# Reordering row 0's way to its attention and the boundary between rows in a fused adaLN transformer block

**Profiler page.** How to read it: one execution, slowest core, us unless ns; L and a number is a source line. 1 busy time by engine, 2 the same in 40 slices (tenths; PEclk the granted TensorE clock), 3 DMA queues, 4 the chain that set the end, 5 groups by cost and what they waited for, 6 DMA issues and landing times.

```text
span 749.3 us, 14252 instructions
## 1 busy us (share of the span) xinstructions
PE 652.2 (87%) x5640; PEld 436.0 (58%) x5640; DVE 410.3 (55%) x617; ACT 321.6 (43%) x472; POOL 193.5 (26%) x268
## 2 busy tenths in 40 slices
PE   4860899899899899899899899899899999878996
PEld 2740356666686365566686356566686466636672
DVE  1562456367745556367845656367745555346554
ACT  3341245626534145635634235626534244425441
POOL 2032575103201464102301474103201476000000
PEclk9585599999999699999999899999999799997997
DMA  8245010002402010001402010002402100000000
GB/s 334 77 151 141 20 59 3 2 1 57 114 1 56 30 58 3 2 1 46 124 0 55 31 58 3 2 1 54 116 1 56 57 2 2 1 1 1 1 0 29
DMA packets 16475, 32.77 MB, mean 44 GB/s; under 512 B 5280, under 2 KB 5920, under 8 KB 16160
## 3 DMA queue, kind: packets, MB, share of 16 engines
q1 hardware_dynamic: 14880, 28.74, 12.9%
q0 software_dynamic: 1536, 3.15, 1.6%
HBM read 12.99 MB, written 2.10 MB: 20 GB/s over the span
## 4 chain that ended last, share of the span: by engine, by line
PE 67%; DVE 9%; SPq 8%; ACT 7%; issue 5%; DMA 3%; DVEq 0%; POOL 0%; ACTq 0%; POOLq 0%
PE bank L1229 8%; PE bank L1401 7%; SPq L390 7%; PE bank L1336 7%; PE bank L1231 7%; PE bank L1230 7%; PE bank L1465 4%; PE bank L1353 3%; PE bank L1379 3%; PE bank L1545 3%; PE bank L1363 3%; PE bank L1547 2%; PE bank L1546 2%; PE bank L1251 2%; PE bank L1600 2%
## 5 line engine op out<-in xcount | busy, mean ns | idle before, releaser
L970 DVE TENSOR_REDUCE arena<-bank 128x8 f32<-128x1024 f32 x64 | 78.1, 1223 | 86.4 <-PE bank L1353 86.2
L1336 PE MATMUL bank<-mask 128*128 128x512 bf16 x256 | 85.1, 417 | 29.6 <-POOL k_wide L500 26.0
L1229 PE MATMUL bank<-n_hi,w_lo 128*128 128x512 f32 x200 | 87.1, 435 | 11.2 <-DVE n_lo L1025 6.0
L1161 DVE TENSOR_TENSOR arena<-arena,bank 128x512 f32<-128x512 f32 (+1 forms) x72 | 49.1, 687 | 82.8 <-ACT arena L755 82.4
L755 ACT ACTIVATE arena<-bank 128x512 f32<-128x512 f32 (+1 forms) x72 | 42.5, 596 | 102.4 <-PE bank L1547 53.2
L1230 PE MATMUL bank<-n_lo,w_hi 128*128 128x512 f32 x200 | 80.9, 404 | 0.0
L1231 PE MATMUL bank<-n_hi,w_hi 128*128 128x512 f32 x200 | 80.8, 404 | 0.0
L705 ACT ACTIVATE tile_f<-bank 128x1024 f32<-128x1024 f32 x64 | 64.2, 1022 | 38.3 <-PE bank L1379 38.2
L500 POOL TENSOR_TENSOR k_wide<-n_lo,head_of 128x512 fp32r<-128x512 f32 x32 | 33.0, 1036 | 155.9 <-PE bank L1547 142.3
L689 ACT CAST q_st<-bank 4x512 fp32r<-4x512 f32 x32 | 18.5, 578 | 116.1 <-PE bank L1363 116.1
L520 POOL TENSOR_SCALAR arena_r<-q_st,const 100x512 fp32r<-100x512 f32 x96 | 64.8, 690 | 0.2
(11 more groups left out here) (157 smaller groups left out, 1238.4 us busy)
## 6 DMA issues: line engine op xcount, KB each, us to landing
q_st<-arena_r SPq DMA_DIRECT2D x96, 64.0 KB, 2.0
k_st<-arena_r SPq DMA_DIRECT2D x48, 64.0 KB, 2.9
k_st<-arena_r POOLq DMA_DIRECT2D x48, 64.0 KB, 2.7
h_next<-in_x SPq DMA_DIRECT2D x4, 512.0 KB, 3.8
tile_f<-in_x SPq DMA_DIRECT2D x4, 512.0 KB, 4.9
out<-arena SPq DMA_DIRECT2D x4, 512.0 KB, 2.7
arena<-in_wmod SPq DMA_DIRECT2D x1, 1536.0 KB, 10.1
n_hi<-q_st SPq DMA_DIRECT2D x24, 64.0 KB, 2.0
```

The source lines that it names most:

```text
L970: nc.vector.tensor_reduce(neg_max[:, 2 * a:2 * a + 2, MROW:KS], slot(("s1", n)).rearrange("p a (h s) -> p a h s", s=P), AX_X, ALU.max, neg ...
L1161: nc.vector.tensor_tensor(pair_tmp[n % 2][0:width], silu_out[n % 2][0:width], up, ALU.mult)\
L1229: nc.tensor.matmul(to, wl[rows, w_cols], ah[rows], start=start, stop=False)
L1336: nc.tensor.matmul(to, mask[:, 0, :], mask[:, which:which + 1, :].broadcast_to([P, GH, P]), start=True, stop=False)
```

**Starting point.**

| | before |
|---|---|
| time, median of 3 runs | 748.44 us (746.32 to 748.56) |
| profiled execution, own time | 751.13 us |
| its span | 749.3 us |
| mean granted TensorE clock | 0.923 |
| TensorE matmul busy | 652.2 us (87%) |
| VectorE / ScalarE / GpSimd busy | 410.3 / 321.6 / 193.5 us |
| chain that ended last | PE 67%, DVE 9%, SPq 8%, ACT 7%, issue 5%, DMA 3% |

**Reference program.**

```python
mod = (silu(c) @ wmod).reshape(B, 6, 1, -1)
sa, ca, ga, sb, cb, gb = ...                       # ga, gb kept at least 0.25 from zero
h = layernorm(x) * (1 + ca) + sa
x = x + ga * attn_ref(h)                           # rmsnorm, qkv, rope, blockwise softmax, w_o, gated MLP
h = layernorm(x) * (1 + cb) + sb
x = x + gb * ffn_ref(h)                            # gate/up/down + low-rank experts, top 2 of 8
```

**Change tried.** Row 0's loads all go out at once, into regions that are empty then (two staging regions move to the halves of q's and k's stacks that are needed last); the constants and the modulation weights are loaded in two parts; the table for Sqrt is loaded early; weight splitting is spread over gaps, one piece of it on GpSimd; row 0's high parts are copied by ScalarE; and matmuls of the modulation take 32 columns of weights. At a row boundary the first two units' scores and the first transposed maxima move ahead of the last projection, with two PSUM slots for them, and GpSimd's value spread goes first.

```diff
-CHUNK_WIDTHS = [TAIL + KT * 3 * D] + 4 * [4 * S]
-CHUNK_WIDTHS += [SPLIT_COLS - sum(CHUNK_WIDTHS)]
+CHUNK_WIDTHS = [TAIL + KT * 3 * D] + 3 * [4 * S]
+CHUNK_WIDTHS += [SPLIT_COLS - sum(CHUNK_WIDTHS) - 2 * S, 2 * S]
+LATE_CHUNK = 4
...
+        with nc.sbuf_tensor("k_f", [P, HEADS // GH, S], F32) as k_f:
+            pass
         k_st = sb("k_st", [P, HEADS // GH, S], F32R)
...
-        neg_max = arena[:, 9, :].rearrange("p (g c) -> p g c", c=P)
+        neg_max = sb("neg_max", [P, GQ, P])
...
-            tile_f[:, 8:12, :], tile_f[:, 12:16, :], tile_f[:, 0:4, :], arena[:, 6:10, :], arena[:, 0:4, :],
-            tile_f[:, 6:8, :])]
+            tile_f[:, 8:12, :], tile_f[:, 12:16, :], q_st[:, 4:8, :].bitcast(F32), k_f[:, 4:8, :],
+            arena[:, 0:4, :], tile_f[:, 6:8, :])]
...
-        for u in range(AHEAD):
-            fills += [("s1", 2 * u), ("s1", 2 * u + 1), ("t", u)]
+        fills = [("s1", 0), ("s1", 1), ("t", 0), ("s1", 2), ("s1", 3), ("t", 1)]
+        slot_of = dict(zip(fills, (0, 1, 0, 1, 0, 1)))
...
 # SyncE
-            sp.dma_start(const[:], consts).then_inc(const_loaded.sem, 16)
-            sp.dma_start(wm, wmod).then_inc(wmod_loaded.sem, 16)
-            for c in (0, 1, 2, 5):
+            sp.dma_start(const[:, FIRST_CONST:], consts[:, FIRST_CONST:]).then_inc(const_loaded.sem, 16)
+            sp.dma_start(wm_parts[0][:, :, front_cols], wm_parts[1][:, :, front_cols]).then_inc(wmod_loaded[0].sem, 16)
+            load_chunk(0)
+            sp.dma_start(const[:, 0:FIRST_CONST], consts[:, 0:FIRST_CONST]).then_inc(trig_loaded.sem, 16)
+            sp.dma_start(mask[:], masks).then_inc(mask_loaded.sem, 16)
+            sp.dma_start(wm_parts[0][:, :, other_cols], wm_parts[1][:, :, other_cols]).then_inc(wmod_loaded[1].sem, 16)
+            for c in (1, 5, 3, 2):
                 load_chunk(c)
-            sp.wait_ge(mod_ready.sem, 2)
-            load_chunk(3)
...
-                    for i in range(4):
-                        highs_back(i, row, 1)
+                    for i in (1, 0, 3, 2):
+                        highs_back(i)
...
-            stack(0, 0)
-            sp.wait_ge(v_proj.sem, v_proj.count(0, 2))
-            for i in range(4):
-                sp.wait_ge(rope_hi.sem, rope_hi.count(0, i + 1))
-                highs_back(i, 0, 0)
+            stack_tile(sp, 0, 0, 0)
+            stack_tile(sp, 0, 1, 0)
+            sp.wait_ge(chunk_lo[2].sem, 1)
+            stack_tile(sp, 0, 2, 0)
...
 # GpSimd: first_units, and before the loop
-                if ahead:
-                    pool.wait_ge(gu_ready.sem, gu_ready.count(row, FT * VARIANTS))
+                spread_values(row, 0, ahead)
                 for u in range(2):
                     spread_keys(row, u, ahead)
-                spread_values(row, 0, ahead)
...
+            pool.wait_ge(chunk_hi[1].sem, 1)
+            nc.gpsimd.tensor_tensor(w_lo[:, cols], stages[1][:, 0:width], w_hi[:, cols].bitcast(F32), ALU.subtract)\
+                .then_inc(chunk_lo[1].sem, 1)
             for i in range(4):
                 rope_cos(0, i, 0)
-            stack_tile(nc.gpsimd, 0, 3, 0)
-            pool.wait_ge(chunk_lo.sem, len(CHUNKS))
+            pool.wait_ge(chunk_lo[5].sem, 1)
             first_units(0, 0)
+            pool.wait_ge(chunk_lo[3].sem, 1)
+            stack_tile(nc.gpsimd, 0, 3, 0)
...
 # ScalarE
+            nc.scalar.preload_act_table(ACT.Sqrt)
+            def high_parts(i):
+                half, is_k = i // 2, i % 2
+                nc.scalar.copy((k_high if is_k else q_high)[:, half, :], rope_hl[i][0].bitcast(F32))\
+                    .then_inc(high_back[i].sem, GQ * 16)
...
+                if not ahead:
+                    copy_v(row, 1, ahead)
+                    act.wait_ge(rope_hi.sem, rope_hi.count(row, 3))
+                    high_parts(0)
+                    high_parts(1)
                 rope_high(row, 3, ahead)
...
-            chunk_highs(range(EARLY_CHUNKS))
+            chunk_high(0)
             front_squares(0, 1, 0)
             deviation(front, 0, 1, 0)
+            chunk_high(1)
+            chunk_high(5)
             front_projections(0, 0)
-            chunk_highs(range(EARLY_CHUNKS, len(CHUNKS)))
+            high_parts(2)
+            high_parts(3)
+            for c in (3, 2, LATE_CHUNK):
+                chunk_high(c)
...
 # VectorE
-                    dve.wait_ge(z_steps.sem, z_steps.count(row, 2))
-                    unit_max(row, 0, 1)
+                    unit_max(row, 1, 1)      # and unit_max(row, 0, 1) ahead of the two z products
...
-            inverse(front, 0, 0, 0)
-            chunk_lows(range(EARLY_CHUNKS))
             front_columns()
             front_modulation(0, 0)
+            inverse(front, 0, 0, 0)
             front_scale(0, 0)
+            chunk_low(0)
             inverse(front, 0, 1, 0)
             front_rms(0, 0)
+            chunk_low(5)
+            other_columns()
             front_rope(0, 0)
-            other_columns()
-            chunk_lows(range(EARLY_CHUNKS, len(CHUNKS)))
+            chunk_low(3)
             unit_max(0, 0, 0)
+            chunk_low(2)
+            unit_max(0, 1, 0)
+            chunk_low(LATE_CHUNK)
...
 # TensorE: end of a row, and before the loop
+                if not is_last:
+                    pe.wait_ge(ff_prod.sem, ff_prod.count(row, FF_STEPS.index((FT - 2, 2)) + 1))
+                    scores_for_max(row, 0, 1)
                 down(FT - 1, 0)
+                if not is_last:
+                    pe.wait_ge(ff_prod.sem, ff_prod.count(row, len(FF_STEPS)))
+                    scores_for_max(row, 1, 1)
                 down(FT - 1, 1)
                 down(FT - 1, 2)
                 if not is_last:
-                    scores_for_max(row, 0, 1)
-                    scores_for_max(row, 1, 1)
+                    second_scores_for_max(row, 1)    # max_transposed(0), then scores 2 and 3
                 pe.wait_ge(z_steps.sem, z_steps.count(row, 3))
...
-                        last = nc.tensor.matmul(mod_ps(where)[:, c, :],
-                                                wm[:, kt * 6 * D + c * P:kt * 6 * D + (c + 1) * P],
+                        for r in range(0, P, 32):
+                            at = kt * 6 * D + c * P + r
+                            last = nc.tensor.matmul(mod_ps(where)[r:r + 32, c, :], wm[:, at:at + 32],
...
+            modulate(range(2 * KT), 0)
             mean_squares(front, 0, 0, 0)
-            modulate(range(2 * KT), 0)
             spread_rstd(front, 0, 0, 0)
```

More of the change, by code:

```diff
@@ L247, in adaln_kernel @@
         small_loaded = signal("small_loaded", 0)
-        wmod_loaded = signal("wmod_loaded", 0)
+        wmod_loaded = [signal(f"wmod_loaded{i}", 0) for i in range(2)]
         const_loaded = signal("const_loaded", 0)
+        trig_loaded = signal("trig_loaded", 0)
         mask_loaded = signal("mask_loaded", 0)
@@ L253, in adaln_kernel @@
         ones_set = signal("ones_set", 0)
-        chunk_hi = signal("chunk_hi", 0)
-        chunk_lo = signal("chunk_lo", 0)
+        chunk_hi = [signal(f"chunk_hi{i}", 0) for i in range(len(CHUNKS))]
+        chunk_lo = [signal(f"chunk_lo{i}", 0) for i in range(len(CHUNKS))]
+        ones_back = signal("ones_back", 0)
         tail_stacked = signal("tail_stacked", 0)
@@ L343, in adaln_kernel @@
                 fills += [("t", u + AHEAD)]
-        slot_of = {fill: n % 3 for n, fill in enumerate(fills)}
+        for n, what in enumerate(fills[6:]):
+            slot_of[what] = (n + 2) % 3
         freed_by = {"s1": max_done, "t": max_rows, "s2": exp_done}
@@ L404, in _ @@
             sp.dma_start(small[:], smalls).then_inc(small_loaded.sem, 16)
-            sp.dma_start(const[:], consts).then_inc(const_loaded.sem, 16)
-            sp.dma_start(wm, wmod).then_inc(wmod_loaded.sem, 16)
-            for c in (0, 1, 2, 5):
+            sp.dma_start(const[:, FIRST_CONST:], consts[:, FIRST_CONST:]).then_inc(const_loaded.sem, 16)
+            wm_parts = [t.rearrange("p (k c) -> p k c", k=KT) for t in (wm, wmod)]
+            front_cols, other_cols = slice(0, 2 * D), slice(2 * D, 6 * D)
+            sp.dma_start(wm_parts[0][:, :, front_cols], wm_parts[1][:, :, front_cols]).then_inc(wmod_loaded[0].sem, 16)
[4 more added lines that the diff above has]
+            for c in (1, 5, 3, 2):
                 load_chunk(c)
-            sp.dma_start(mask[:], masks).then_inc(mask_loaded.sem, 16)
-            sp.wait_ge(mod_ready.sem, 2)
-            load_chunk(3)
             at, width = PLAIN["o"]
@@ L422, in _ @@
             sp.wait_ge(front.n_lo_ready.sem, KT)
-            load_chunk(4)
+            load_chunk(LATE_CHUNK)
             def load(to, row, loaded):
@@ L430, in stack, with highs_back @@
                     stack_tile(sp, row, i, ahead)
-            def highs_back(i, row, ahead):
+            def highs_back(i):
                 half, is_k = i // 2, i % 2
@@ L465, in row_steps @@
                     .then_inc(stored.sem, 16)
-            stack(0, 0)
```

(95 more changed lines are left out.)

22 lines of the change are left out of this document (11 added, 11 removed).

**Outcome.** The edit saved 4.9% of the run time.

| | before | after |
|---|---|---|
| time, median | 747.38 us (745.8 to 748.56, 4 runs) | 710.87 us (710.45 to 711.5, 4 runs) |
| span of the profiled execution | 749.3 us | 709.7 us |
| mean granted TensorE clock | 0.923 | 0.956 |
| first projection starts | 34.22 us | 28.10 us |
| first scores start | 75.18 us | 49.44 us |

The ratio is 0.9513 (95% interval 0.949 to 0.9537): 36.5 us faster. The request for the next row's x stands at the same place in every row, so it divides the 39.6 us between the two profiled spans (3 us more than between the medians): 19.4 us before row 1's request, then 8.0 (170.3 to 162.3), 4.5 (167.3 to 162.7) and 7.7 (318.2 to 310.5). About half was gained in front of row 0's attention, half at the three row boundaries.

The account below looks back on a forecast made before the run. It took one chain of waits before row 0's first scores as the bound, no engine being full until then. 748.4 less 25 for row 0 and 5.5 for the boundaries gave 718 us, range 710 to 727.

Parts of the forecast that it names:

- The two halves of the sum: Row 0's earlier first scores, 25 us net, and the three row boundaries, 5 to 6 us in all.
- The boundaries: At three row boundaries, second scores and maxima move ahead of the last projection into TensorE's waits: 5 to 6 us in all.
- The step that failed: At each row boundary: TensorE still has the same work, so 2 us each, at most 4.
- Row 0: Before row 0's first scores: they start near 47 instead of 75, 28 us earlier, less 3 given back: 25 net.
- The mechanism: In row 0, high parts come from ScalarE copies instead of SyncE's behind 36 stacking transfers, so first scores start near 47.
- The projection was forecast at 26: Row 0's first projection starts near 26 instead of 34.22, from the short constant load and moved weight subtractions.
- The short constant load: Ahead of row 0's first normalization, which waited for the whole constant table until 8.5 us: should save 3 us.
- what is given back between the first scores and the shifted ones: After row 0's first scores, GpSimd's issuing and two weight subtractions on VectorE take back 3 us.
- VectorE's weight subtractions between the maxima: In row 0, two weight subtractions, 4.49 us a pair before, stand between the maxima; part of the 3 us allowed.
- GpSimd's 6.1 us of issuing: In row 0, GpSimd issues 12 stacking transfers after the first spreads, about 6.4 us; part of the 3 us allowed.
- The strongest way to a slower end: Early scores wait for high parts, TensorE standing 11 us each boundary, row 0 gaining only 25: 756 us; slower 0.02.

**Why the prediction was right, and where its sum was not.**

The time lies in the forecast's range, at its lower end: 710.9 us, where 718 was the likeliest and 710 to 727 the range. The two halves of the sum were both mis-sized, the boundaries by some 15 us too little and row 0 by 6 to 9 us too much; that the total still fell inside the range, by less than 1 us, is luck.

**What caused the outcome.** Two gains of like size. The row boundary's new order, put alone into the kernel before, brought 20.4 us (748.65 to 728.21). The rest, some 16 us, is row 0's earlier attention, whose first scores start at 49.44 instead of 75.18 us.

**The boundaries were forecast at 5.5 us and brought about 20.** The step that failed gave each boundary 2 us, at most 4, because TensorE still has the same work. The work is the same, its speed is not. In the kernel before, TensorE waited 1.36 us ahead of its last two down products (until 242.21 us); 2 us later, near 244.3, the granted clock fell from 2.4 to 1.2 GHz and stayed there through the last projection (3.73 us, to 250.7); it rose, fell again near 254.6 in a second wait of 2.32 us, and stayed low to 261, through the next row's first shifted scores. In the changed kernel the first unit's two scores fill the first wait, the second unit's maxima are done before the row ends, the clock is 1.00 throughout, and the projection takes 1.91 us. That the clock is a cause of its own was shown by filling the waits of the kernel before with matmuls that nobody reads: 8.4 us faster, clock 1.00 at every boundary, order unchanged. The other part is the order: with the clock held in both, row periods were 166.0 and 165.7 us with the old order (the added matmuls among them, which delayed the next step by at most 0.5 us at the first boundary) and 162.3 and 162.7 with the new one. The Trainium skill, "TensorE: Matmul & The Clock Gate", section "What's actually happening", says that the clock follows how busy TensorE has been lately; the traces agree in so far as filling the waits kept it at 1.00 at all three boundaries. The length of the last wait alone did not decide here: the changed kernel waits 1.29 us behind the same projection and keeps its clock. The rows for a better forecast were there: in the kernel before this projection's matmuls took 1061 ns in the median and 592 at the least.

**Both halves of the new order are needed.** With only unit 0's scores early the kernel took 737.95 us, with only unit 1's early 726.4, with the whole old order 736.3, against 710.9. In each of these the clock fell again: with only the first unit's early, TensorE waited 1.83 us right ahead of the projection; with only the second unit's early, 1.91 us for the first maxima. In the versions with the second unit's scores late VectorE also stood 4 us at the loop's jump, so their times are not the order's and the clock's alone.

**Row 0 was forecast at 25 us net and brought 16 by the medians, 19 by the traces.** The mechanism was right: with the high parts again brought by transfers the kernel took 724.56 us, 13.7 more. Two terms were mis-sized. The projection was forecast at 26 and started at 28.10, because a weight subtraction newly on GpSimd (4.51 us) ran while VectorE split the normed input (3.64 us instead of 1.35); given to VectorE, the projection started at 25.34. (The short constant load saved 2.0 us, not the 3 forecast.) And 3 us were allowed for what is given back between the first scores and the shifted ones; it was 6.7 (25.74 us earlier at the one, 19.08 at the other). TensorE waited there 5.97 us for a small transfer of ones that SyncE issued behind 12 stacking transfers. Moving that wait away gained 5.6 us at the first shifted scores, but only 2.4 at the first contexts and no more than a microsecond at the end, so it was one of several terms of like length: VectorE's weight subtractions between the maxima and GpSimd's 6.1 us of issuing, which the forecast had named, stand next to it; how much each of these holds was not measured. With the late wait for the ones, no subtraction on GpSimd and three weight subtractions on VectorE ahead of the rope, the kernel took 701.55 us.

**The strongest way to a slower end, TensorE waiting 11 us a boundary for the high parts, did not happen**: at the first boundary GpSimd finished spreading the keys at 218.4 us, and the scores that read them started at 219.8 behind other matmuls.

**What stays open.** Row 0's part alone, with the old boundary, brought only 12.4 us (748.65 to 736.26), so the two parts alone add up to 32.8 of the 36.5 us. VectorE stood 4 us at each of the loop's two jumps there, which neither the kernel before nor the changed one shows. In this version the profile counts 20 packets on one queue that loads instructions, some of them at these jumps, and 10 in the kernel before and the changed one; that VectorE waits for its code there is likely, and why only there is open.

**What to carry to other kernels.**

Where a stretch's matmuls take twice what the same instruction takes elsewhere, ask what TensorE waited for just ahead of it: moving later work into that wait can return the clock for what follows, and so more than the wait itself. Look then for the next wait: here a half of the new order filled one and left another, and the clock fell all the same. A part of a reordering may be worth nothing alone and much beside the other, so test the halves and the whole. A large GpSimd element-wise operation can hold a small VectorE step until it ends; here the projection started 2.8 us earlier with the same subtraction in VectorE's own gaps.

**What the runs showed of the hardware that was not expected.**

- The granted clock fell to 1.2 GHz within 2.1 us of the end of a wait of only 1.36 us, while matmuls ran, and stayed there for 6.4 us in which TensorE was busy throughout. The length of the wait does not tell: behind 1.29 us in the changed kernel the clock held, and behind the same 0.61 us, with the old order put back, it fell in the version with three PSUM slots and held through the next projection in the one with two.
- A VectorE scaling of 128x8 elements took 4.32 us instead of 0.17 while a GpSimd subtraction with two SBUF operands ran, and ended within 0.03 us of it. The Trainium skill, "SBUF — State Buffer", section "Who interferes with whom", describes a port pair that VectorE and GpSimd share as a lock held for a whole instruction; this pair of rows agrees, and so does the split of the normed input at 3.64 us.
- VectorE stood 4 us at the jump back of a loop in three versions of one kernel, all three with the second unit's scores behind the jump, and not at all in the others; the kernel before has these scores there too and did not stand. In exactly these three the instruction queue q14 carried 20 packets instead of 10 or 11, with 8 KB packets around the jumps (at 232.10, 234.59 and 237.07 us about a standstill from 232.4 to 236.4).
- Matmuls added to hold the clock made a kernel slower: 709.36 against 701.55 us. The clock was at 1.00 from 26 to 53 us instead of 0.5 to 0.85, but at 0.50 and 0.77 from 58 to 68 us instead of 0.63 and 1.00.
